# Edge loop of a graph network: the count products of the next visit between the sums and the transpose of this one

## The diff under test

The count products leave their place behind the sums of their own visit. In visit v TensorE now does the sums of v, the count products of v+1, the side product of v, and the transpose of v. The count products of visit 0 stand ahead of the loop. After the loop ScalarE waits for the one group of count products more that the last visit makes.

```diff
@@ ScalarE, after the loop
+            ac.wait_ge(counts_full[0], n_rounds + 2)
             ac.wait_ge(counts_safe, 1)
@@ TensorE
+            def count(s, i):
+                pe.wait_ge(hot_ready[s], i + 1)
+                pe.wait_ge(flushed[s], i + 1)
+                for j in range(GROUP):
+                    mm = nc.tensor.matmul(psum[SLOTS + s][0:TP, 0:TILES * WIN], src_hot[s][:, j, :], key_hot[s][:, j, :],
+                                          start=(j == 0), stop=(j == GROUP - 1))
+                mm.then_inc(counts_full[s], 1)
+
             def visit(s, i):
                 pe.wait_ge(rows_landed[s], i * 16 + 16)
...
                 mm.then_inc(sums_full[s], 1)
-                for j in range(GROUP):
-                    mm = nc.tensor.matmul(psum[SLOTS + s][0:TP, 0:TILES * WIN], src_hot[s][:, j, :], key_hot[s][:, j, :],
-                                          start=(j == 0), stop=(j == GROUP - 1))
-                mm.then_inc(counts_full[s], 1)
+                count((s + 1) % SLOTS, i if s < SLOTS - 1 else i + 1)
                 if isinstance(i, int):
                     beside(i * SLOTS + s)
                 pe.wait_ge(sums_copied[s], i + 1)
                 nc.tensor.transpose(psum[s][:, P:2 * P], sums[s], ident[:, :]).then_inc(sums_T[s], 1)
 
             n_rounds = rounds(pe)
+            count(0, 0)
```

## The program it belongs to

```python
head, tail = src, dst
msg = node_tokens[head] + relation_tokens          # relation_tokens: edge_attr, 41250 x 512
msg = msg @ Wm.T + bm
agg = segment_sum(msg, tail, num_segments=1250)
deg = segment_sum(ones, tail, num_segments=1250)
agg = agg / maximum(deg, 1.0)[:, None]
update = concatenate((node_tokens, agg), -1) @ Wu.T + bu
...
agg2 = segment_sum(x[src], dst, num_segments=1250)  # second layer, same edges
```

## The kernel as it stood

| | before |
|---|---|
| median of 3 runs | 926.51 us |
| profiled execution | 924.88 us, span 923.1 us |
| TensorE matmul busy | 738.9 us (80%) |
| VectorE busy | 485.3 us (53%) |
| ScalarE busy | 192.8 us (21%) |
| DMA | 178.55 MB, mean 193 GB/s |
| mean granted clock of TensorE | 0.907 |

### One profiled run, no edit

One profiled execution on the slowest core, in us unless ns is written; L12 is line 12 of the kernel. 1 busy time (PEld: TensorE's weight loads), 2 busy tenths in 40 slices (PEclk: granted clock), 3 DMA queues, 4 the chain that ended last, 5 costly groups with the idle time before them and its releaser, 6 DMA issues.

```text
span 923.1 us, 14660 instructions
## 1 busy us (share of the span) xinstructions
PE 738.9 (80%) x5060; PEld 457.8 (50%) x5060; DVE 485.3 (53%) x1421; ACT 192.8 (21%) x358; POOL 198.2 (21%) x223
## 2 busy tenths in 40 slices
PE   1388989989859799973499970669999999799864
PEld 1255556555548583442355540448755455455431
DVE  6298989988794117773133332555033202340988
ACT  5022221111122001221000000122233312343113
POOL 3001000000016002257000004554000000120698
PEclk9999999999998899875599995679999999989788
DMA  9899989999979997025657774234420000400003
GB/s 226 303 365 362 360 334 387 378 347 365 340 265 337 367 349 262 1 68 153 220 160 248 248 248 125 85 84 175 159 115 1 0 1 0 180 6 1 0 0 112
DMA packets 61538, 178.55 MB, mean 193 GB/s; under 512 B 9537, under 2 KB 37185, under 8 KB 50200
## 3 DMA queue, kind: packets, MB, share of 16 engines
q1 hardware_dynamic: 52504, 167.30, 50.8%
q0 software_dynamic: 8960, 10.29, 4.2%
HBM read 135.25 MB, written 42.28 MB: 192 GB/s over the span
## 4 chain that ended last, share of the span: by engine, by line
PE 59%; DMA 18%; DVE 9%; POOL 6%; issue 4%; ACT 2%; SPq 1%; DVEq 0%; POOLq 0%; ACTq 0%
PE psum L1286 15%; DMA X<-in_edge_attr 12%; PE psum L1407 9%; PE psum L1337 6%; PE psum L1530 5%; PE psum L1541 4%; DVE late L1234 4%; PE psum L1586 4%; PE psum L1488 4%; PE psum L1326 3%; DMA HT<-slots,W 3%; POOL slots L651 3%; PE psum L1342 2%; POOL ln_rs L626 2%; PE psum L1520 1%
## 5 line engine op out<-in xcount | busy, mean ns | idle before, releaser
L1337 PE MATMUL psum<-X 128*32 128x128 f32 x1728 | 60.4, 282 | 41.7 <-DMA X<-in_edge_attr 31.5
L626 POOL TENSOR_TENSOR ln_rs<-ln_ve,small 125x1 f32<-125x1 f32 x60 | 45.0, 750 | 226.1 <-DVE ln_ve L893 224.3
L1407 PE MATMUL psum<-AT,hi 125*128 125x500 f32 (+1 forms) x240 | 61.1, 394 | 36.6 <-ACT hi L738 35.1
L958 DVE TENSOR_SCALAR spare<-U,X 128x200 bf16<-128x200 f32 x328 | 83.5, 319 | 0.0
L1337 PEld LDWEIGHTS psum<-X 128*32 128x32 f32 x1728 | 46.0, 112 | 62.9 <-DMA X<-in_edge_attr 41.6
L1407 PE MATMUL psum<-AT,lo 125*128 125x500 f32 (+1 forms) x240 | 59.6, 389 | 15.5 <-DVE lo L1021 15.5
L1407 PEld LDWEIGHTS psum<-AT,hi 125*128 125x128 f32 x240 | 45.2, 216 | 47.3 <-ACT hi L738 31.6
L1286 PE MATMUL psum<-HT,W 128*128 128x417 f32 (+1 forms) x192 | 67.3, 512 | 0.0
L730 ACT ACTIVATE X<-psum 128x128 f32<-128x128 f32 x81 | 22.4, 277 | 196.7 <-PE psum L1337 196.7
L1286 PE MATMUL psum<-HT,late 128*128 128x417 f32 (+1 forms) x144 | 57.2, 553 | 3.2 <-DVE late L1234 2.3
L1407 PEld LDWEIGHTS psum<-AT,lo 125*128 125x128 f32 x240 | 44.5, 212 | 24.7 <-DVE lo L1021 17.5
(11 more groups left out here) (238 smaller groups left out, 1219.2 us busy)
## 6 DMA issues: line engine op xcount, KB each, us to landing
X<-in_edge_attr SPq DMA_DIRECT2D x54, 1024.0 KB, 6.6
spare<-in_edge_attr SPq DMA_DIRECT2D x27, 1024.0 KB, 6.7
slots<-zeros SPq DMA_DIRECT2D x1, 27648.0 KB, 90.6
spare<-slots SPq DMA_DIRECT2D x10, 768.0 KB, 6.1
slots<-U SPq DMA_DIRECT2D x8, 768.0 KB, 6.7
W<-in_moe_w SPq DMA_DIRECT2D x10, 512.0 KB, 6.2
W<-in_w SPq DMA_DIRECT2D x2, 2048.0 KB, 11.2
late<-in_tv_w SPq DMA_DIRECT2D x1, 4096.0 KB, 15.1
```

The source lines that it names most:

```text
L626: pl.tensor_tensor(o, v, minus_half[0:v.shape[0], :], ALU.pow).then_inc(inv_std_ready, 1)
L958: nc.vector.tensor_scalar(key_hot[s][:, j, :], iota_key, keys[s][:, j:j + 1], None, ALU.is_equal)
L1337: mm = nc.tensor.matmul(psum[s][HOT * f:HOT * (f + 1), 0:P], dst_hot[s][:, j, :], edge_rows[s][:, j * D + f * P:j * D + (f + 1) * P], star ...
L1407: mm = nc.tensor.matmul(b[:, 0:w], part[0:TP, n % (2 * GROUP), f * P:(f + 1) * P], AT3[:, s, c:c + w], start=opens, stop=False, skip_group ...
```

## Expected

The prediction took transfers and VectorE together to bound the kernel before. A loop of 340 us instead of 232 added nearly 110 us to 926.5, giving 1036; a few us for the clock made 1039 us, range 1015 to 1062.

## On the chip

The kernel now needs 11.9% more time.

The changed kernel has a median of 1039.02 us in six runs (1031.14 to 1041.75) against 924.6 us for the kernel before in its own six (921.59 to 932.71). The ratio is 1.119, 95% interval 1.1149 to 1.123: slower by 12%.

The account below looks back on a forecast made before the run.

Parts of the forecast that it names:

- a ring between TensorE and VectorE: Edge loop: transpose waits behind next visit's count products, whose one-hots VectorE makes just before the flush needing that transpose; 4.1 us.
- What bounded the kernel before: Edge loop, 140 to 180 us: transfers busy 0.99 and VectorE 36.59 us of 40 bind together, TensorE one visit behind VectorE.
- The length of the ring: Per visit with a side product: 1.96 us one-hots, 1.68 to the flush, 0.35 to next one-hots, about 0.13 signal; 4.1 us.
- The signal: Between VectorE's last one-hot operation and TensorE's count products: about 0.13 us per visit, the author's estimate.
- What stays hidden: Edge loop: the sums of 1.1 us fit beside VectorE's 2.3 us and cost nothing; the transfers stay hidden too.
- Visits without a side product: Edge loop: eleven visits, some 0.8 us shorter than those with one, 37 us together.
- The layer norm statistics: Ten in VectorE's order in the edge loop, about 1.28 us each with waits, from a 0.68 us first step; add 13 us.
- The clock: A clock that dips as TensorE idles may add a few us, lifting the forecast from 1036 to 1039 us.
- the row term: Edge loop: ten visits whose side product is a single-row product take about 0.3 us more.
- The sum: Edge loop of 81 visits: 290 us with side product, 37 without, 13 of statistics; 340 us instead of 232.
- The stages behind the loop: All that follows the edge loop was to stay as it is, adding nothing.

## Afterwards

### Why the prediction was right, and where its terms were off

**The main cause, a ring between TensorE and VectorE: right.** The prediction said that the transpose of a visit would stand behind count products that need the next visit's one-hots, which VectorE makes just before the flush that needs the transpose, so that the overlap is gone and the path closes into a ring. Measured, a visit with a side product takes 4.05 us at full clock (from the one-hots at 234.26 us to the next at 238.31), against 2.9 us on average before. In 77 visits the load of TensorE's count products waits for one-hots, 135.2 us in all; in 78 the flush waits for the transpose, 140.3 us. With the one-hots made one visit earlier, and TensorE's order as in the slow kernel, the time was 921.23 us; with the count products of the next visit behind the transpose it was 923.34 us. Both take back all of the 114 us that the change cost. Either edit opens the ring at one point. The two gaps of one visit, 1.49 us on TensorE and 1.46 us on VectorE, name each other's operations.

**What bounded the kernel before: misread in part.** The forecast named the transfers and VectorE. In the same 40 us, 140 to 180, the chain of work that ended last has no VectorE in it; it runs through TensorE's lines and the edge rows:

```profile
by line: DMA X<-in_edge_attr 34.3%; PE psum L1337 29.3%; PE psum L1326 20.7%; PE psum L1342 9.7%; PE psum L1348 3.2%; issue 2.1%; PE psum L1366 1.1%; SPq L361 0.4%; SPq L471 0.2%
```

VectorE was busy 36.59 us of the 40, but TensorE 39.00. The ring does not rest on this reading, and the forecast of it stands.

**The length of the ring: right to within 0.1 us.** The forecast, 4.1 us, added 1.96 us of one-hots, 1.68 us from count products to flush, 0.35 us to the next one-hots and an estimated 0.13 us of signal. Measured were 1.95, 1.68, 0.36 and 0.06. The signal was sized double; the others are durations that the kernel before already showed, and a change of order left them alone.

**What stays hidden: right.** The sums (1.08 us) run while VectorE works, and the transfers no longer limit, at a DMA share of 0.67 in the loop. Visits without a side product take 3.17 us, 0.88 us less than those with one, where 0.8 was forecast. With the side product behind the transpose the visits that carry one took 3.17 us too, and the kernel 957.8 us.

**The layer norm statistics: mis-sized.** They were put at 1.28 us in each of ten visits. At full clock such a visit takes 5.13 us, 1.08 more than 4.05. The kernel before already had this size, in the step from one flush to the next one-hots:

```profile
79.41 0.23 DVE L976 TENSOR_TENSOR U<-psum,U 128x80 f32 x1
...
80.83 0.23 DVE L951 TENSOR_SCALAR X<-U 128x8 f32 x1
```

That is 1.42 us with the statistics between, against 0.35 us without them. The forecast took 1.28 us from the statistics' own start at 79.55 and added all of it to a ring that already held the 0.35 us.

**The clock: mis-sized.** The forecast of 1039 us stands 3 us above its sum of 1036, for a clock that dips while TensorE idles. No run shows this term of 3 us, which was the author's estimate, and none tried whether idling is the cause. What the runs show in its place is, first, that the lowest clocks stand in slices where TensorE is mostly idle. The page of the kernel before, in 40 slices of 23.1 us, busy share of TensorE and granted clock in tenths:

```profile
PE   1388989989859799973499970669999999799864
PEclk9999999999998899875599995679999999989788
```

The three slices with a clock of 5, from 415 to 462 and from 554 to 577 us, have TensorE at 3, 4 and 0; the slices with TensorE at 9 have a clock of 8 or 9, but the first two, with TensorE at 1 and 3, have 9 as well. Second, in the loop of the changed kernel, 11 visits without statistics have a mean granted clock of 0.50 to 0.87 and take 4.7 to 5.5 us. Together that is 13.7 us over 4.05 each, of which about 1 us is the row term (a side product with a single row as operand, in ten visits) that three of them carry: about 13 us for the clock. Two stretches, busy times by engine, then granted clock, DMA share, GB/s; the first from the count products of a long visit to its flush, the second a visit at 4.05 us:

```profile
271.08:274.10 3.02, 3.02 (x11) 1.53 (x15) 0.23 (x1) 0.00 (x0) 0.00 (x0) 0.50 0.75 255
275.20:279.25 4.05, 2.56 (x39) 1.56 (x39) 2.48 (x11) 0.43 (x2) 0.00 (x0) 1.00 0.67 239
```

At a granted clock of 0.50 count products, side product and transpose take 3.02 us to the flush instead of 1.68, and the ring 5.38 us (268.72 to 274.10) instead of 4.05. Ahead of these low stretches TensorE had idled about 1.5 us in visit after visit; the kernel before, whose loop keeps it busy 204.29 of 231.72 us, has 0.99 on average. But of the 70 visits with a side product 51 kept a clock of 1.00 though TensorE waits for one-hots in them too, so what picks the others stays open.

**The sum: two visits too many, and the total close partly by luck.** The forecast set a loop of 81 visits, 340 us, against 232 us. But the 232 us, 40.82 to 272.54, hold 79 visits, because the first flush of the kernel before is at 19.19 us and the second at 40.82. For 79 visits the forecast's own terms give about 333 us, 101 us more than before. Measured were 343.35 us, 111.6 more. By terms: 70 visits of 4.05 and nine of 3.17 are 312 us, the statistics at 1.08 are 11, the clock 13, and 7 remain for the row terms (0.32 us where they show alone, 3 for ten) and single visits. So the two visits too many, 7 us, and the oversized signal and statistics stood in for most of what the clock and single visits took beyond the forecast. The stages behind the loop, forecast as unchanged, were 5.0 us shorter in the profiled execution. That execution took 1031.14 us, the least of the six; over its whole span it had the highest mean granted clock of them, 0.894 against 0.869 to 0.892. The forecast of 1039 us and the median of 1039.02 us agree this closely by luck: the ring was understood, and smaller errors cancelled.

**What was missed in the course of the tests.** Moving the side product behind the transpose was to give 970 to 985 us and gave 957.8. The estimate took only the visits' lengths at full clock and left out the low clock stretches, of which the loop with the shorter ring has fewer; its mean granted clock was 0.98 instead of 0.92.

**What stays open.** Why the stages behind the loop were 5 us shorter in the changed kernel was not tried. They took 645.52 us there and 645.14 us with the side product behind the transpose, against 650.56 us before and 649.7 us in both repaired kernels, each in one profiled execution. Nor was it tried whether TensorE's idle time in the ring is what brings the clock down, or why the two repaired kernels have ratios of 0.994 and 0.995 to the kernel before: their loops in the profiled executions, 235.19 and 234.97 us, are not shorter than its 231.72.

### What to carry to other kernels

Before an operation is moved ahead of another in the instruction order of an engine, ask what it waits for, and whether the producer of that stands, in its own order, in front of something that waits for the operation now held back. If so, two engines that overlapped become one chain per iteration (here 4.05 us a visit, against 2.9 us on average before), and its length can be added up from the trace before: producer's time, consumer's time to the signal, and what comes between. Any work that stands inside that chain, even an independent product, then costs time in every iteration (here 0.88 us for a side product of 1.04 us); move it out of the chain, or let the producer run one iteration further ahead.

### What the hardware showed that was not expected

Stretches at the lower clock lengthened the ring: 11 of 79 visits took between 4.7 and 5.5 us instead of 4.05 (4.37 with the row term) with a granted clock of 0.50 to 0.87, and the loop's mean granted clock was 0.92, against 0.99 in the kernel before. With the side product outside the chain, TensorE being busy 204.39 of 269.40 us, the mean was 0.98. The signal from VectorE's last one-hot operation to TensorE's first count product took 0.06 us, with the operation's end at 236.21 us and the product's start at 236.27 us.
